# A mixture stage with tiles of 128 rows, all experts' weights held on chip, and copies of the first matrix made per tile

## The edit

Tiles have 128 rows, so there are 39 of them. All eight packs of weights are loaded once per mixture, at the start of its block, into a resident buffer. TensorE reads the second matrix and VectorE the second bias there, at an address that is computed from the tile's expert, which each of these engines loads from memory into a register; the first matrix is copied by VectorE for each tile into one of four places (`w1_here`), and the features have four places instead of two. The first biases of all tiles are gathered by VectorE ahead of the residual network's additions. The hidden activations lie in a buffer of the attention stage that is free by then, and the rows of a later tile are fetched once the token numbers of an earlier one have been copied (`noted`), no longer once its output has been added.

```diff
-ROWS = 256
+ROWS = 128
 SLOTS = TOKENS // ROWS + EXPERTS - 1
...
-        n_past = sb("n_past", [1, SLOTS])
-        past = sb("past", [1, SLOTS, E])
+        n_past = sb("n_past", [P, SLOTS])
+        past = sb("past", [P, SLOTS, E])
+        expert = sb("expert", [P, SLOTS])
+        chosen = sb("chosen", [P, SLOTS, E])
+        b1_all = sb("b1_all", [P, E, FC])
+        b1_terms = sb("b1_terms", [P, SLOTS, FC, E])
+        b1_here = sb("b1_here", [P, SLOTS, FC])
+        w1_here = sb("w1_here", [P, W_RING, FFN])
...
-        weights = sb("weights", [P, W_RING, PACK])
+        weights = sb("weights", [P, E, PACK])
         rows_in = sb("rows_in", [P, W_RING, R, D + 1])
         row_token = sb("row_token", [P, W_RING, R], U32)
-        feat = sb("feat", [P, 2, ROWS])
-        hidden = sb("hidden", [P, 2, FC, SEQ])
+        feat = sb("feat", [P, W_RING, ROWS])
+        hidden = [q[:].rearrange("p a t -> p (a t)").bitcast(F32).rearrange("p (c t) -> p c t", c=FC)
+                  for q in k.q_stack]
         rows_out = sb("rows_out", [P, W_RING, R, D])
         returned = z
...
+
+        def expert_pack(e):
+            return weights[:, bass.ds(e, 1), :].rearrange("p e f -> p (e f)")
...
 
         @block.sync
         def _(sp):
-            def fetch_weights(n, s):
-                e = sp.value_load(tile_expert[0:1, bass.ds(n, 1)], min_val=0, max_val=E - 1)
-                sp.dma_start(weights[:, s, :], k.a["mlp"][bass.ds(e, 1)].rearrange("e p f -> (e p) f")
-                             ).then_inc(w_loaded[s], 16)
-
             def fetch_rows(n, s):
                 sp.dma_start(rows_in[:, s], sorted_dram[bass.ds(n * ROWS, ROWS), :].rearrange(
                     "(p r) d -> p r d", r=R)).then_inc(rows_loaded[s], 16)
 
-            sp.wait_ge(routed, 2)
-            for n in range(W_RING - 1):
-                fetch_weights(n, n)
+            sp.dma_start(b1_all[:], k.a["mlp"][0:E, :, B1_AT:B1_AT + FC].rearrange("e p c -> p e c")
+                         ).then_inc(b1_loaded, 16)
+            for e in range(E):
+                sp.dma_start(weights[:, e, :], k.a["mlp"][e]).then_inc(w_loaded, 16)
             sp.wait_ge(scattered, 16 * TILES)
             for n in range(W_RING - 1):
                 fetch_rows(n, n)
@@ -1193,10 +1201,9 @@
 
                 before = (s - 1) % W_RING
                 if not isinstance(n, int) or n >= 1:
-                    sp.wait_ge(out_moved, n)
+                    sp.wait_ge(noted, n)
                 if not isinstance(n, int) or n + W_RING - 1 < SLOTS:
                     fetch_rows(n + W_RING - 1, before)
-                    fetch_weights(n + W_RING - 1, before)
 
             over_slots(sp, one, 0)
...
+            def expert_of(n):
+                return pe.value_load(tile_expert[0:1, bass.ds(n, 1)], min_val=0, max_val=E - 1)
+
             def go_up(n, s):
-                pe.wait_ge(w_loaded[s], 16 * ((n - s) // STEP) + 16)
+                pe.wait_ge(w1_copied, n + 1)
                 pe.wait_ge(moved, n + 1)
                 for c in range(FC):
                     if isinstance(n, int) and n < 2:
@@ -1278,11 +1288,11 @@
                         pe.wait_ge(gelu, FC * n - 2 * FC + c + 2)
                     at = FC * (s % 2) + c
                     last = pe.matmul(ps_h[:, at // 2, at % 2 * ROWS:(at % 2 + 1) * ROWS],
-                                     w1_of(weights[:, s], c), feat[:, s % 2, :], start=True, stop=True)
+                                     w1_of(w1_here[:, s], c), feat[:, s, :], start=True, stop=True)
                     if c % 2 == 1:
                         last.then_inc(up, 1)
...
-            def go_down(n, s):
+            def go_down(n, s, e):
                 pe.wait_ge(gelu, FC * n + FC)
                 if isinstance(n, int) and n < 2:
                     pe.wait_ge(r_added, TPB * BATCH)
@@ -1291,21 +1301,24 @@
                 for r in range(R):
                     for c in range(FC):
                         last = pe.matmul(ps_y[:, s % 2, r * P:(r + 1) * P],
-                                         hidden[:, s % 2, c, r * P:(r + 1) * P],
-                                         w2_of(weights[:, s], c), start=(c == 0), stop=(c == FC - 1))
+                                         hidden[s % 2][:, c, r * P:(r + 1) * P],
+                                         w2_of(expert_pack(e), c), start=(c == 0), stop=(c == FC - 1))
                 last.then_inc(down, 1)
 
             def one(n, s):
                 if not isinstance(n, int) or n + 1 < SLOTS:
                     turn(n + 1, (s + 1) % STEP)
+                held[s] = expert_of(n)
                 go_up(n, s)
                 if not isinstance(n, int) or n >= 1:
-                    go_down(n - 1, (s - 1) % STEP)
-
+                    go_down(n - 1, (s - 1) % STEP, held[s - 1] if s else expert_of(n - 1))
+
+            held = {}
             pe.wait_ge(routed, 3)
             turn(0, 0)
+            pe.wait_ge(w_loaded, 16 * E)
             over_slots(pe, one, 0)
-            go_down(SLOTS - 1, (SLOTS - 1) % STEP)
+            go_down(SLOTS - 1, (SLOTS - 1) % STEP, held[(SLOTS - 1) % STEP])
...
@@ -1330,10 +1343,11 @@
                     at = FC * (s % 2) + c
                     if c % 2 == 0:
                         act.wait_ge(up, FC // 2 * n + c // 2 + 1)
-                    act.activation(hidden[:, s % 2, c, 0:ROWS],
+                    act.activation(hidden[s % 2][:, c, 0:ROWS],
                                    ps_h[:, at // 2, at % 2 * ROWS:(at % 2 + 1) * ROWS], ACT.Gelu,
-                                   bias=b1_of(weights[:, s], c)).then_inc(gelu, 1)
-
+                                   bias=b1_here[:, bass.ds(n, 1), c]).then_inc(gelu, 1)
+
+            act.wait_ge(b1_ready, FC + 1)
             over_slots(act, one, 0)
...
-            link(dve.tensor_tensor(past[:], ends[0:1, :].unsqueeze(1).to_broadcast([1, SLOTS, E]),
+            link(dve.tensor_tensor(past[:], ends[:].unsqueeze(1).to_broadcast([P, SLOTS, E]),
                                    bcast_free(k.slot_marks[:], E), ALU.is_le))
             link(dve.tensor_reduce(n_past[:], past[:], AX.X, ALU.add))
-            dve.tensor_scalar(tile_expert[:], n_past[:], float(E - 1), None, ALU.min).then_inc(routed, 1)
+            dve.tensor_scalar(tile_expert[:], n_past[0:1, :], float(E - 1), None, ALU.min).then_inc(routed, 1)
...
             link(dve.tensor_reduce(best[:, 0], dst[:], AX.X, ALU.add))
             link(dve.tensor_copy(position[:], best[:, 0]))
             dve.sem_inc(routed, 2)
+
+            link(dve.tensor_scalar(expert[:], n_past[:], float(E - 1), None, ALU.min))
+            link(dve.tensor_tensor(chosen[:], bcast_free(expert[:], E),
+                                   k.slot_marks[:, 0:E].unsqueeze(1).to_broadcast([P, SLOTS, E]), ALU.is_equal))
+            dve.wait_ge(b1_loaded, 16)
+            for c in range(FC):
+                dve.tensor_tensor(b1_terms[:, :, c, :], chosen[:],
+                                  b1_all[:, :, c].unsqueeze(1).to_broadcast([P, SLOTS, E]),
+                                  ALU.mult).then_inc(b1_ready, 1)
+            dve.wait_ge(b1_ready, FC)
+            dve.tensor_reduce(b1_here[:], b1_terms[:], AX.X, ALU.add).then_inc(b1_ready, 1)
             dve.wait_ge(res_ready, 1)
...
+            def expert_of(n):
+                return dve.value_load(tile_expert[0:1, bass.ds(n, 1)], min_val=0, max_val=E - 1)
+
             def move_feat(n, s):
 
+                held[s] = expert_of(n)
+                if not isinstance(n, int) or n >= W_RING:
+                    dve.wait_ge(up, FC // 2 * (n - W_RING + 1))
+                dve.tensor_copy(w1_here[:, s], expert_pack(held[s])[:, 0:FFN]).then_inc(w1_copied, 1)
                 dve.wait_ge(turned, n + 1)
-                if not isinstance(n, int) or n >= 2:
-                    dve.wait_ge(up, FC // 2 * (n - 1))
                 if not isinstance(n, int) or n >= W_RING:
                     dve.wait_ge(out_stored[s], 16 * R * ((n - s) // STEP))
                 dve.tensor_copy(row_token[:, s, :], rows_in[:, s, :, D].bitcast(U32)).then_inc(noted, 1)
-                dve.tensor_scalar(feat[:, s % 2, :], ps_l[:, s % 2, 0:ROWS], k.ln[:, 2:3], k.ln[:, 3:4],
+                dve.tensor_scalar(feat[:, s, :], ps_l[:, s % 2, 0:ROWS], k.ln[:, 2:3], k.ln[:, 3:4],
                                   ALU.mult, ALU.add).then_inc(moved, 1)
 
-            def move_out(n, s):
+            def move_out(n, s, e):
                 dve.wait_ge(down, n + 1)
                 if not isinstance(n, int) or n >= W_RING:
                     dve.wait_ge(out_stored[s], 16 * R * ((n - s) // STEP))
-                b2 = weights[:, s, B2_AT:].unsqueeze(1).to_broadcast([P, R, D])
-                dve.tensor_tensor(rows_out[:, s], ps_y[:, s % 2, 0:ROWS].rearrange("p (r d) -> p r d", r=R),
-                                  b2, ALU.add).then_inc(out_moved, 1)
```

(25 more changed lines are left out.)

## The program it belongs to

```python
probs = jax.nn.softmax(xt @ gate_w, axis=-1)
gate_val = jnp.max(probs, axis=-1, keepdims=True)
expert_idx = jnp.argmax(probs, axis=-1)
oh = jax.nn.one_hot(expert_idx, E, dtype=xt.dtype)
xe = jnp.einsum('te,td->etd', oh, xt)
he = jax.nn.gelu(jnp.einsum('etd,edf->etf', xe, W1) + b1[:, None, :], approximate=False)   # 8 x 128 x 512
ye = jnp.einsum('etf,efd->etd', he, W2) + b2[:, None, :]                                   # 8 x 512 x 128
moe_out = jnp.einsum('te,etd->td', oh, ye) * gate_val
rm = jax.nn.gelu(xt @ rW1 + rb1, approximate=False) @ rW2 + rb2
coef = jax.nn.softmax(xt @ coef_w + coef_b, axis=-1)
ff = moe_out * coef[:, 0:1] + rm * coef[:, 1:2]
```

## Baseline

| what | before |
|---|---|
| median of 3 runs (lowest to highest) | 1704.47 us (1701.73 to 1707.24) |
| profiled execution: own time, span | 1704.64 us, 1702.8 us |
| PE (TensorE) busy in the span | 1441.3 us (85%) |
| DVE (VectorE) / ACT (ScalarE) / POOL (GpSimd) busy | 1304.1 / 1147.3 / 604.8 us |
| up product, L1280, both mixtures | 368 records of 379 ns (median) |
| down product, L1293, both mixtures | 736 records of 275 ns (mean) |
| gelu of a tile's chunk, L1333 | 184 of 470 ns |
| indirect store, L1490 | 92 issues of 983 ns |
| weights' loads in the tile loop | 46 of 578.0 KB |

### Its profile

One profiled execution on the slowest core, in us unless ns is written; L12 is line 12 of the kernel. 1 busy time (PEld: TensorE's weight loads), 2 busy tenths in 40 slices (PEclk: granted clock), 3 DMA queues, 4 the chain that ended last, 5 costly groups with the idle time before them and its releaser, 6 DMA issues. The chain is left out here.

```text
span 1702.8 us, 32458 instructions
## 1 busy us (share of the span) xinstructions
PE 1441.3 (85%) x12048; PEld 629.2 (37%) x12048; DVE 1304.1 (77%) x1948; ACT 1147.3 (67%) x1651; POOL 604.8 (36%) x913
## 2 busy tenths in 40 slices
PE   2579999999899947489999999457999999989993
PEld 1212222222768944112222223321222222277893
DVE  7499999996653237899999996749999999665322
ACT  5659888888343425368898887565888988733341
POOL 5622333232154544422323331262233233215453
PEclk9869999999699978779999999677999999969997
DMA  8411222211024741411222211041122221102475
GB/s 234 167 63 52 66 65 64 62 49 23 1 78 128 222 114 50 139 62 53 65 63 67 61 42 23 1 170 64 54 65 64 63 64 44 23 1 81 136 217 157
DMA packets 95544, 136.91 MB, mean 80 GB/s; under 512 B 22703, under 2 KB 71103, under 8 KB 94646
## 3 DMA queue, kind: packets, MB, share of 16 engines
q1 hardware_dynamic: 84266, 125.29, 24.1%
q0 software_dynamic: 11136, 9.72, 1.9%
HBM read 91.33 MB, written 44.19 MB: 80 GB/s over the span
## 5 line engine op out<-in xcount | busy, mean ns | idle before, releaser
L957 DVE TENSOR_REDUCE maxes<-f_att_ring 128x2 f32<-128x1024 f32 x512 | 605.7, 1220 | 38.5 <-PE f_att_ring L846 16.6
L1000 ACT ACTIVATE f_att_probs<-f_att_ring 128x1024 f32<-128x1024 f32 x512 | 518.7, 1025 | 63.2 <-PE f_att_ring L867 55.1
L886 PE MATMUL f_psl<-f_att_probs,v 128*9 128x256 f32 x4096 | 320.1, 385 | 3.5 <-DVE f_att_inverse L947 3.2
L957 DVE TENSOR_REDUCE maxes<-a_att_ring 128x2 f32<-128x1024 f32 x256 | 302.9, 1220 | 16.8 <-PE a_att_ring L846 5.9
L1000 ACT ACTIVATE a_att_probs<-a_att_ring 128x1024 f32<-128x1024 f32 x256 | 259.4, 1025 | 32.3 <-PE a_att_ring L867 28.4
L846 PE MATMUL f_att_ring<-k_stack,q_stack 48*128 48x512 bf16 x1024 | 207.0, 403 | 64.8 <-DMA k_stack<-k_dram 31.5
L867 PE MATMUL f_att_ring<-q_stack,k_stack 51*128 51x512 bf16 x1024 | 203.1, 393 | 1.9 <-DVE maxes L957 1.9
L886 PE MATMUL a_att_ps_o<-a_att_probs,v 128*9 128x256 f32 x2048 | 160.3, 386 | 1.7 <-DVE a_att_inverse L947 1.6
L1333 ACT ACTIVATE f_moe_hidden<-f_moe_psh,f_moe_weights 128x256 f32<-128x256 f32 x184 | 76.7, 470 | 113.0 <-PE f_moe_psh L1280 112.1
L846 PE MATMUL a_att_ring<-k_stack,q_stack 48*128 48x512 bf16 x512 | 103.7, 404 | 34.9 <-DMA k_stack<-k_dram 18.3
L1490 POOL DMA_INDIRECT done_dram<-f_moe_rows_out,f_moe_row_token x92 | 90.4, 983 | 105.9 <-DVE f_moe_rows_out L1452 91.9
(11 more groups left out here) (201 smaller groups left out, 1875.2 us busy)
## 6 DMA issues: line engine op xcount, KB each, us to landing
f_moe_weights<-in_mlp SPq DMA_DIRECT2D x46, 578.0 KB, 3.9
q_stack<-q_dram SPq DMA_DIRECT2D x96, 96.0 KB
k_stack<-k_dram SPq DMA_DIRECT2D x96, 96.0 KB
q_dram<-f_proj_part SPq DMA_DIRECT2D x16, 384.0 KB, 2.6
k_dram<-f_proj_part SPq DMA_DIRECT2D x16, 384.0 KB, 4.9
q_stack<-q_dram SPq DMA_DIRECT2D x96, 64.0 KB
k_stack<-k_dram SPq DMA_DIRECT2D x96, 64.0 KB
sorted_dram<-zero SPq DMA_DIRECT2D x2, 2967.0 KB, 15.6
```

What stands on the lines that cost most here:

```text
L886: last = pe.matmul(ps_o[32 * g:32 * g + VW, j % 2, q], v_sb[:, b, kt, 4 * j + g, :], probs[:, (8 * j + 2 * kt + g // 2) % PROBS, g % 2, q] ...
L957: dve.tensor_reduce(by_pair[:, quarter, :, c], ring_slot("queries", r * UNITS + w), AX.X, ALU.max).then_inc(q_maxed, 1)
L1000: act.activation(probs[:, v % PROBS], ring_slot("keys", b * UNITS + v), ACT.Exp, scale=SCALE).then_inc(exp_done, 1)
```

## Expected

It took the return of a place to bound the tile at 2.35 us: 39 tiles make 91.7 us, 5.9 more per layer; with 0.6 for routing and 1 given back, twice 5.5 is 11 us: 1715 us, range 1686 to 1756.

## On the chip

Change in run time: +0.74%.

The changed kernel takes 1717.68 us (median of 8 runs, 1713.42 to 1721.33) against 1705.51 us of the kernel before (8 runs): ratio 1.0074, 95% interval 1.0063 to 1.0085. It is slower by about 12 us.

The account below looks back on a forecast made before the run.

Parts of the forecast that it names:

- TensorE sets the pace before, and half of its tile is 1.87 us: Expert stage: TensorE needs 3.73 us per 256-row tile, 1.87 after halving; alone, 39 tiles take 72.7 us, 13 less per layer.
- Taking the weights' transfers out of the loop is worth nothing by itself: Tile loop: the weights' transfers leave it, but TensorE wasn't waiting for them, so this alone gains nothing.
- The return of a place holds the tile: Tile n waits for tile n-4's store: 4.7 us from addition to reuse instead of 6.12, so about 2.4 us per tile.
- The register loads hide, on VectorE in the tile and on TensorE partly in the wait: Expert-number load per tile: VectorE's fits into 2.35 us with copy and features, part of TensorE's hides in its wait.
- the forecast tile of 2.35 us: Expert stage: estimate just under the 2.4 us worked out, as empty tiles land sooner; 39 tiles take 91.7 us.
- the faster one: Lone store lands about a microsecond sooner, TensorE hides its loads: tile about 2.0 us, kernel 1688 us; faster overall 0.3.
- the slower one: Loads stay exposed on TensorE: tile 2.7 us, kernel about 1745 us; no chance of its own, slower overall 0.55.
- 0.6 us for routing: Routing in each layer: slightly longer, adding about 0.6 us.
- the shorter last store: Last store of each layer: being shorter, it gives back 1 us.

## Afterwards

### Why the prediction was right, and where its terms were off

The prediction was 1715 us, slower; measured are 1717.68 us, 12 us more than before.

**The main cause.** TensorE's work per tile halved as the smaller tile promised, but two things beside it don't halve with a tile: the return of one of the four places for token numbers and output rows, which needs an indirect store to land, and the register load of the tile's expert number, which TensorE and VectorE now do for every tile. With both, a tile takes 2.4 us instead of TensorE's own 1.9, and the stage with 39 such tiles (94.1 and 97.3 us in the two mixtures) is longer than the one with 23 tiles of 3.73 us (87.8 and 88.3 us). With eight places, and with the register loads replaced by fixed expert addresses, the kernel took 1680.49 us, 37 us less than the changed kernel and 1.5% less than the kernel before, at 1.90 us per tile. Eight places alone gave 1703.45 us, the fixed addresses alone 1702.21 us: each alone takes back about two fifths of the 37 us, so neither is the cause by itself.

- *TensorE sets the pace before, and half of its tile is 1.87 us: right.* With both hold-ups removed the tile measured 1.90 us, and TensorE was busy 60.00 of 60.00 us.
- *Taking the weights' transfers out of the loop is worth nothing by itself: in line with the trace.* TensorE was busy 59.78 of 60 us before, at a DMA share of 0.71.
- *The return of a place holds the tile: right as a mechanism, mis-sized as a term.* The forecast was 4.7 us from an addition to the reuse of its place, hence 2.4 us per tile from the places alone. Measured are 3.71 us in the changed kernel and mostly 3.3 to 4.0 us without register loads, where the places alone hold the tile at 2.12 us. The step that failed is taking one store's issue off the 6.12 us that the kernel before, with two stores per tile, takes from an addition to the reuse of its place, and keeping the landing, 2.6 us after the end of the second issue; a store of the changed kernel mostly landed in time for the copy 1.4 to 1.7 us after the end of its issue. Whether it lands sooner because it is alone or because the weights' transfers are gone was not separated.
- *The store's landing as such.* From the start of its issue on GpSimd to the copy that it releases a store took 566.85 - 564.58 = 2.27 us in the kernel without register loads, and the second of two stores 570.66 - 567.11 = 3.55 us in the kernel before. The Trainium skill, DMA: Bandwidth & Descriptors, "Anatomy of one DMA — SWDGE (gpsimd) path", puts a fixed cost of about 2.0 us on such a transfer, mostly the receipt from the memory that is written. The trace agrees in size for the lone store, not for the second of two, and it doesn't show what the time is spent on. One store carries 128 rows before and after, so the smaller tile made the stores fewer per tile and not smaller.
- *The register loads hide, on VectorE in the tile and on TensorE partly in the wait, and so add nothing to the sum: wrong.* Without them on both engines the kernel was 15.5 us faster (1702.21 us), with eight places 23.0 us faster. On VectorE the copy of a tile's first matrix starts 0.92 us after the start of the addition before it with a load between them and 0.21 us without; on TensorE the up product starts 569.37 - 568.79 = 0.58 us after the transpose where the load is exposed, 0.11 us without a load. Removing the load from one engine alone did next to nothing (1714.83 us without TensorE's, 1718.2 us without VectorE's): on VectorE the wait for the store took its place (14.9 us in 60 instead of 1.9).
- *So the forecast tile of 2.35 us was near the measured 2.4 us by luck, for a reason that was half right*: the store was charged about 1 us too much on its way and the loads, about half of the loss, nothing. The two misses nearly cancel. Two other outcomes had been named. Of the faster one (a lone store lands about a microsecond sooner, and TensorE hides its register loads) the first half came true; of the slower one (the loads stay exposed on TensorE, a tile of 2.7 us) the exposure did, in some of the tiles. Worked out as the other sums are, a tile of 2.7 us gives 1743 us and not 1745.
- *The rest of the sum.* 0.6 us for routing was met in the first mixture, the scatters then took 1.3 us longer on top; the shorter last store gave back about 2 us per mixture instead of 1.
- *The tile stage of the second mixture* took 97.3 us, 3.2 us more than that of the first. By windows (window, length, busy time and records of PE, PEld, DVE, ACT and POOL, granted clock, DMA share, GB/s):

```profile
1604.00:1607.00 3.00, 3.00 (x29) 2.96 (x28) 1.53 (x5) 2.07 (x8) 1.33 (x2) 1.00 0.16 48
1607.00:1610.00 3.00, 1.18 (x10) 0.94 (x10) 0.67 (x3) 0.22 (x1) 0.65 (x1) 1.00 0.08 27
1610.00:1613.00 3.00, 3.00 (x16) 2.82 (x15) 0.95 (x4) 1.22 (x4) 0.98 (x1) 0.52 0.24 67
```

One wait for a store left TensorE busy for only 1.18 of 3.00 us, and in the next 3 us the granted clock was 0.52, near the lower level of 1.2 GHz, so that it did about half of its work there. No run isolated this; it is one stretch in one execution. Idle stretches of TensorE of like length in other kernels (2.35 us without its register loads, 2.16 us without VectorE's, both in the first mixture) were followed by a granted clock of 1.00, so the idle time alone doesn't explain the fall.

What stays open is why the two hold-ups nearly add up rather than hide behind each other: against the kernel with neither, the loads alone cost 23.0 us, the four places alone 21.7 us, and both 37.2 us. A likely reason is that with four places a delay in one tile can't be made up in the next ones; this is argued, not shown.

### What to carry to other kernels

When a tile is halved, list what does not halve: here the landing of a store and a register load. Work out the pace that a ring of places gives (the time of a whole round, from one use of a place over the compute and the store's landing to its next use, divided by the number of places), and give the ring more places before making tiles smaller. A short wait in the profile does not bound what its removal is worth: VectorE's visible waits for stores were 3.9 us in the first mixture and 4.5 us in the second, and eight places gave 14 to 16 us. And if removing one suspect changes nothing, remove it together with the other before you rule it out.

### What the runs showed of the hardware

- A register load of one number, followed by the use of the register in an address, kept VectorE idle for 0.63 us and, where TensorE showed it, moved the up product by 0.47 us (0.58 against 0.11 us behind the transpose).
- TensorE loads a number for every tile, between transpose and up product, but pays for it only in some. In the four tiles shown the up product starts 0.18 us (561.81 - 561.63), 0.28, 0.76 and 0.58 us after the transpose; the third waited for features, the fourth for the issue. The Trainium skill, Advanced Engine Details and Errata, "Sequencer Loop", says that the sequencer executes control instructions itself while other engine instructions can be queued. If a register load counts as one of them, the trace agrees as far as the first two tiles go, where a load whose like kept VectorE idle for 0.63 us shows on TensorE as at most 0.17 us more than the 0.11 without it.
- The matrix copy of 128x512 took 0.43 us on VectorE and did not hold up the tile once the loads were gone and there were eight places: TensorE was then busy 60.00 of 60 us.
